# A recommender tower: pairwise field products made for two tiles of samples at a time

### What is the reference?

```python
# B = 2048 samples, 32 fields, 64 numbers to an embedding, 496 pairs of fields (i < j)
e = stack([tbl_f[ids[:, f]] for f in range(32)], axis=1)        # gathered rows: 2048 x 32 x 64
p, q = e[:, ROW_IDX], e[:, COL_IDX]                             # the two fields of each pair
z = einsum('bne,hne,bnh->bn', p, kernel, q)                     # kernel: 64 x 496 x 64, fp32
h = concatenate([z, dense_ctx], axis=1)                         # 496 + 16 = 512
h = maximum(h @ W_top1 + b_top1, 0)                             # 512 -> 512
h = maximum(h @ W_top2 + b_top2, 0)                             # 512 -> 256
y = h @ W_top3                                                  # 256 -> 1
```

### What was edited?

Two tiles are worked on together, in 64 steps. An upright slot is done once for each of the two tiles. A turned slot is split into two steps, each with eight pairs of fields for the 256 samples of both tiles: its weights are the same matrices, but each is loaded once for 256 columns. E, eT, z and psZ are laid out for pairs, psZ is filled and emptied twice per pair of tiles (half of the columns of z for both tiles), the MLP always takes 256 samples, and the first gathers fetch the fields of both tiles, group by group. The order of the slots and the shares of VectorE, ScalarE and GpSimd in the sums are set anew.

```diff
-TURNED_RING = 8
+TURNED_RING = 6
-ORDER = ("first second",
-         "turned0 cross0 cross0 turned0 first second",
-         "turned0 cross1 turned1 cross0 cross0 turned1 cross1 turned0 first second",
-         "cross0 cross1 turned2 cross0 turned1 turned2 cross0 cross1 turned2 cross0 turned1 turned2 first second")
+ORDER = ("f00 f00 t01 s00 t01 s00 c01 c01 c01 t01 c01 t01 f11 s11 t02 f11",
+         "t02 s11 c12 t12 c12 t12 c02 c02 c02 t12 c02 t02 t12 c12 t02 c12",
+         "f22 t23 f22 t23 s22 s22 c03 c03 t13 c03 t23 c03 t23 t13 c13 c13",
+         "c03 t13 c03 t13 t23 c03 t23 c03 c13 c13 t23 f33 t23 s33 s33 f33")
...
-HALVED_SHARE = {12: 7, 14: 7, 21: 7, 24: 7}
-HALVED = (7, 14, 19, 24, 27)
-HALVED_FROM = 2
+HALVED_SHARE = {15: 7, 26: 7, 31: 8, 19: 5, 28: 7, 11: 5}
+HALVED = (1, 3, 5, 8, 10, 13, 15, 18)
+HALVED_FROM = 1
...
-    MLPS = [(0,)] + [(2 * x - 1, 2 * x) for x in range(1, TILES // 2)] + [(TILES - 1,)]
...
-        E = sb("E", [P, 2, NF, D], F32)
-        eT = sb("eT", [P, 2, NF // 2, P], F32)
+        E_low = sb("E_low", [P, 2, 2, NF // 2, D], F32)
+        E_high = sb("E_high", [P, 2, NF // 2, D], F32)
+        eT = sb("eT", [P, STACKS, 2 * P], F32)
...
-            for f in range(GF, NF):
-                gather(0, f)
-                if f % PAUSE_AFTER == PAUSE_AFTER - 1:
-                    keep_apart(f // PAUSE_AFTER)
...
+            pool.wait_ge(idx_second, 16)
+            first = [(0, 1, f) for f in range(GF)]
+            first += [(g, b, f + x) for g in range(1, GROUPS) for f in range(0, GF, 2) for b in (0, 1) for x in (0, 1)]
+            for n, (g, b, f) in enumerate(first, GF):
+                gather(0, g, b, f)
+                if n % PAUSE_AFTER == PAUSE_AFTER - 1:
+                    keep_apart(n // PAUSE_AFTER)
...
-                    nc.vector.tensor_tensor(place_turned(t, s).rearrange("p (q b) -> p q b", b=P),
-                                            T[:, s_ring(t, s), :].rearrange("p (q b) -> p q b", b=P),
-                                            eT[:, u, j:j + 1, :].broadcast_to([P, 2 * GS, P]), ALU.mult).then_inc(mult_done, 1)
+                    nc.vector.tensor_tensor(place_turned(t, n).rearrange("p (q b) -> p q b", b=2 * P),
+                                            T[:, s_ring(t, n), :].rearrange("p (q b) -> p q b", b=2 * P),
+                                            eT[:, GS * h + a:GS * h + a + 1, :].broadcast_to([P, GS, 2 * P]), ALU.mult).then_inc(mult_done, 1)
...
                 if kind == "turned":
-                    for m in range(GS):
+                    for y in (0, 1):
+                        m = 2 * b + y
                         for x in (0, 1):
                             rows = slice(x * D, x * D + D)
-                            last = nc.tensor.matmul(T[:, s_ring(t, s), x * BANK + m * P:x * BANK + (m + 1) * P],
-                                                    kst[rows, at + m * P:at + (m + 1) * P], eT[rows, t % 2, GS * g + m, :],
+                            last = nc.tensor.matmul(T[:, s_ring(t, n), x * BANK + y * 2 * P:x * BANK + (y + 1) * 2 * P],
+                                                    kst[rows, at + m * P:at + (m + 1) * P], eT[rows, GS * g + m, :],
                                                     start=True, stop=True)
```

More of the change, by code:

```diff
@@ L16 @@
 GS = GF // 2
+QUAD = 32
 T_RING = 3
 SHARED_RING = 6
-TURNED_RING = 8
+TURNED_RING = 6
 BURST = 2
 SUM_LAG = 6
-LAST_SUM_LAG = 3
-QUAD = 32
-ORDER = ("first second",
-         "turned0 cross0 cross0 turned0 first second",
-         "turned0 cross1 turned1 cross0 cross0 turned1 cross1 turned0 first second",
-         "cross0 cross1 turned2 cross0 turned1 turned2 cross0 cross1 turned2 cross0 turned1 turned2 first second")
+LAST_SUM_LAG = 4
+ORDER = ("f00 f00 t01 s00 t01 s00 c01 c01 c01 t01 c01 t01 f11 s11 t02 f11",
[3 rows of a table added]
+KIND = {"f": "first", "s": "second", "t": "turned", "c": "cross"}
 PAUSE_AFTER = 4
@@ L54 @@
-LAST_STEP = {('l1', 0): (1, 10), ('l1', 1): (1, 13), ('l1', 2): (1, 18), ('l1', 3): (1, 20), ('l2', 0): (1, 21), ('l2', 1): (1, 26), ('l3', 0): (1, 28)}
+TR_STEP = (-14, -10, -6, -3, 6, 8, 24, 26)
+Z_STEP = (39, 69)
+MLP_STEP = {('l1', 0): 76, ('l1', 1): 81, ('l1', 2): 86, ('l1', 3): 95, ('l2', 0): 99, ('l2', 1): 107, ('l3', 0): 110}
+LAST_STEP = {('l1', 0): 76, ('l1', 1): 80, ('l1', 2): 86, ('l1', 3): 95, ('l2', 0): 101, ('l2', 1): 108, ('l3', 0): 111}
 def plan(fields):
-    slots = []
-    for h in range(fields // GF):
-        f = [GF * h + x for x in range(GF)]
[L60 to L71, removed]
-            else:
[L74 to L77, removed]
@@ new lines, in plan @@
+    slots, order, made, going = [], [], [0] * (fields // GF), {}
+    for word in " ".join(ORDER).split():
+        kind, g, h = KIND[word[0]], int(word[1]), int(word[2])
+        if word in going:
+            order.append((going.pop(word), 1))
+            continue
+        f = [GF * h + x for x in range(GF)]
+        if kind in ("cross", "turned"):
+            a = made[h] // h
+            made[h] += 1
+            new, old = f[2 * a:2 * a + 2], [GF * g + x for x in range(GF)]
+            if kind == "cross":
+                halves = [[(new[x], j) for j in old] for x in (0, 1)]
+            else:
+                halves = [[(i, j) for i in old[x::2] for j in new] for x in (0, 1)]
+        elif kind == "first":
+            a, halves = GS - 1, [[(i, j) for i in (f[x], f[x + 2]) for j in f[4:8]] for x in (0, 1)]
+        else:
+            a, halves = GS - 1, [[(f[i + 4 * k], f[j + 4 * k]) for k in (0, 1) for i, j in ((2, 1), (0, 2), (0, 3))],
+                                 [(f[i + 4 * k], f[j + 4 * k]) for k in (0, 1) for i, j in ((1, 0), (3, 1), (3, 2))]]
+        going[word] = len(slots)
+        order.append((len(slots), 0))
+        slots.append(((kind, g, h, a), halves))
@@ L80, in bank_of @@
+    return slots, order
 def bank_of(kind, x):
@@ L98, in runs, with z_columns @@
     return out
-def z_columns(slots, dense):
-    turned = [s for s, ((kind, *_), _) in enumerate(slots) if kind == "turned"]
+def z_columns(slots, order, dense):
+    turned = [x for x in order if slots[x[0]][0][0] == "turned"]
     cross = [s for s, ((kind, *_), _) in enumerate(slots) if kind == "cross"]
-    piece = [QUAD * x + len(turned) for x in range(4 * P // QUAD)]
-    rest = QUAD - len(turned)
+    own = len(turned) // 2
+    piece = [QUAD * x + own for x in range(4 * P // QUAD)]
     columns = []
     for s, ((kind, _, h, _), halves) in enumerate(slots):
-        n = len(halves[0]) + len(halves[1])
         if kind == "turned":
-            k = turned.index(s)
-            columns.append([q % 4 * P + (k % 2 * 2 + q // 4) * QUAD + k // 2 * 2 + j for q in range(n // 2) for j in (0, 1)])
+            at = []
+            for x in (0, 1):
+                for m in range(GS):
+                    k = turned.index((s, m // 2))
+                    p, k = k // own, k % own
+                    at += [(2 * p + m % 2) * P + (k % 2 * 2 + x) * QUAD + k // 2 * 2 + j for j in (0, 1)]
+            columns.append(at)
         elif kind == "cross":
             k = cross.index(s)
[L115 to L119, removed]
-        else:
-            columns.append(list(range(piece[4 * h] + GF, piece[4 * h] + GF + n)))
+            at = piece[k // 3 * 4 + k % 3]
+            columns.append(list(range(at, at + 2 * GF)))
+        else:
+            spare = [piece[4 * h + x] + 2 * GF + y for x in ((0, 1) if kind == "first" else (2,)) for y in range(GS)]
+            at = piece[4 * h + 3] + (0 if kind == "first" else GF)
+            columns.append(list(range(at, at + GF)) + spare)
     dense_at = [piece[4 * b + 3] + 2 * GF + y for b in range(4) for y in range(dense // 4)]
@@ L135, in dlrm_tower @@
     M1, M2 = H1 // P, H2 // P
-    SLOTS = plan(NF)
-    NS = len(SLOTS)
+    SLOTS, ORDERED = plan(NF)
+    NK, NS = len(SLOTS), len(ORDERED)
     SIZE = [len(halves[0]) + len(halves[1]) for _, halves in SLOTS]
[L139 to L143, removed]
@@ L144, in dlrm_tower @@
-    assert sorted(sum(Z_COLUMNS, DENSE_AT)) == list(range(KC * P))
[L145 to L152, removed]
+    K_AT = [sum(SIZE[:s]) for s in range(NK)]
@@ new lines, in dlrm_tower @@
+    KINDS = [SLOTS[s][0][0] for s, _ in ORDERED]
+    UPRIGHT = [n for n in range(NS) if KINDS[n] != "turned"]
+    TURNED = [n for n in range(NS) if KINDS[n] == "turned"]
+    Z_COLUMNS, DENSE_AT = z_columns(SLOTS, ORDERED, DC)
+    assert NS == 2 * NK and sum(SIZE) == NP and NP + DC == KC * P and KC == 4 and 2 * D == P and B % (4 * P) == 0
+    assert sorted(sum(Z_COLUMNS, DENSE_AT)) == list(range(KC * P))
+    assert len(TURNED) % (2 * BURST) == 0 and BURST % 2 == 0 and DC % KC == 0 and len(UPRIGHT) % 2 == 0 and SHARED_RING % 2 == 0
@@ new lines, in whole @@
+    def whole(blocks):
+        return 1 + max(n for n, at in enumerate(UPRIGHT) if min(Z_COLUMNS[ORDERED[at][0]]) // P < blocks)
+    STEPS = PAIRS * NS
+    of = [SLOTS[s][0] for s, _ in ORDERED]
```

(185 more changed lines are left out.)

285 lines of the change are left out of this document (135 added, 150 removed).

### What does the profiler show before the change?

The page is one execution under the profiler, slowest core; times in us unless marked ns, Lnnn a source line. Parts: engine busy times, 40 slices in busy tenths (PEclk is TensorE's granted clock), DMA queues, the critical chain, the costliest instruction groups (busy, mean ns, idle before and its releaser), DMA issues.

```text
span 794.3 us, 21477 instructions
## 1 busy us (share of the span) xinstructions
PE 754.2 (95%) x6940; PEld 477.6 (60%) x6940; DVE 701.8 (88%) x680; ACT 696.8 (88%) x5393; POOL 569.9 (72%) x597
## 2 busy tenths in 40 slices
PE   2888999999999999999999999999999999999997
PEld 1545566565665566666666566656566656666665
DVE  1698899999989999899899999899998998999874
ACT  0597898989999898998989899998989989899875
POOL 7777777777878777787777777777776877777010
PEclk9999999999999999999999999999999999999999
DMA  3871111111111111011110111111111111101000
GB/s 89 263 223 28 28 28 29 23 27 24 25 24 24 24 25 26 22 24 26 24 25 22 27 23 24 25 26 24 25 25 24 23 25 26 25 22 23 2 1 1
DMA packets 33138, 28.29 MB, mean 36 GB/s; under 512 B 19705, under 2 KB 20738, under 8 KB 33026
## 3 DMA queue, kind: packets, MB, share of 16 engines
q0 software_dynamic: 16384, 16.81, 9.4%
q1 hardware_dynamic: 16642, 10.11, 4.5%
HBM read 26.87 MB, written 0.01 MB: 34 GB/s over the span
## 4 chain that ended last, share of the span: by engine, by line
PE 74%; ACT 11%; DVE 6%; issue 5%; POOL 3%; DMA 1%; DVEq 0%; POOLq 0%
PE T L631 31%; PE T L619 16%; PE psE L580 11%; PE psZ L647 10%; ACT prod L435 10%; PE psE L567 4%; POOL E L364 3%; DVE prod L505 2%; DVE prod_t L487 1%; DVE z L530 1%; DVE prod L508 1%; PE psZ L575 1%; DMA E<-tbl,idx 1%; ACT eT L408 1%; PE T L663 0%
## 5 line engine op out<-in xcount | busy, mean ns | idle before, releaser
L435 ACT ACTIVATE prod<-prod 128x64 f32<-128x64 f32 x2621 | 626.6, 243 | 7.9 <-DVE prod L505 6.2
L364 POOL DMA_INDIRECT E<-tbl,idx x512 | 485.1, 948 | 167.4 <-issue 109.4
L435 ACT ACTIVATION_READ_ACCUMULATOR prod<-prod 128x1 f32 x2621 | 497.5, 190 | 0.0
L631 PE MATMUL T<-kst,eT 64*128 64x512 f32 (+3 forms) x2304 | 345.6, 422 | 12.4 <-issue 5.1
L505 DVE TENSOR_TENSOR prod<-T,E 128x1024 f32<-128x1024 f32 x192 | 231.3, 1215 | 29.7 <-PE T L631 27.7
L487 DVE TENSOR_TENSOR prod_t<-T,eT 128x1024 f32<-128x1024 f32 x192 | 232.1, 1216 | 17.8 <-PE T L619 17.8
L619 PEld LDWEIGHTS T<-eT,kst 64*128 64x128 f32 x3072 | 193.5, 189 | 87.3 <-issue 37.9
L631 PEld LDWEIGHTS T<-kst,eT 64*128 64x128 f32 x2304 | 170.0, 190 | 92.3 <-issue 60.4
L619 PE MATMUL T<-eT,kst 64*128 64x128 f32 x3072 | 209.5, 278 | 1.8 <-issue 1.2
L530 DVE TENSOR_REDUCE z<-prod 128x16 f32<-128x1024 f32 (+5 forms) x161 | 138.8, 870 | 2.4 <-POOL prod L374 2.4
L374 POOL TENSOR_TENSOR prod<-prod 128x384 f32<-128x384 f32 (+2 forms) x71 | 79.7, 1122 | 40.0 <-DVE prod L505 26.2
(11 more groups left out here) (38 smaller groups left out, 88.1 us busy)
## 6 DMA issues: line engine op xcount, KB each, us to landing
E<-tbl,idx POOLq DMA_INDIRECT x512, 2.4
kst<-K_T SPq DMA_DIRECT2D x28, 256.0 KB, 3.1
w<-W_top SPq DMA_DIRECT2D x1, 1024.0 KB
kst<-K_T SPq DMA_DIRECT2D x4, 192.0 KB, 4.5
w<-W_top SPq DMA_DIRECT2D x1, 512.0 KB
z<-dense_ctx SPq DMA_DIRECT2D x16, 8.0 KB
idx<-ids SPq DMA_DIRECT2D x1, 240.0 KB
y_out_dram<-y SPq DMA_DIRECT2D x7, 1.0 KB
```

Of the source, the lines that this page charges most:

```text
L364: nc.gpsimd.indirect_dma_start(out=E[:, u, f, :], out_offset=None, in_=tables[f], in_offset=bass.IndirectOffsetOnAxis(ap=idx[:, t, f:f + 1 ...
L435: last = nc.scalar.activation(x, x, ACT.Copy, accum_out=z[:, t % 2, Z_COLUMNS[s][m]:Z_COLUMNS[s][m] + 1])
L631: last = nc.tensor.matmul(T[:, s_ring(t, s), bank + m * D:bank + (m + w) * D], eT[rows, t % 2, i // 2, :], kst[rows, at + m * D:at + (m + ...
```

### How fast was the old version?

| | |
|---|---|
| time of the runs | 795.8 us |
| profiled execution's own time | 796.15 us |
| its span | 794.3 us, granted TensorE clock 0.998 |
| TensorE busy (matmuls) | 754.2 us, 95% |
| TensorE busy (weight loads) | 477.6 us, 60% |
| VectorE busy | 701.8 us, 88% |
| ScalarE busy | 696.8 us, 88% |
| GpSimd busy | 569.9 us, 72% |
| chain that ended last | TensorE 74%, ScalarE 11%, VectorE 6% |
| VectorE idle before its products, waiting for TensorE | 17.8, 27.7, 22.9 and 9.7 us (the four kinds of slot) |

### What was predicted before the run?

The prediction took TensorE to set the pace in the steady part and gathers to pace the start. It summed 795.8 - 17 (turned slots) + 12 (start) = 791 us, range 779 to 806, with faster at 0.57.

### Did it help?

Run time went up by 1.5%.

The changed kernel takes 808.0 us (median of 7 runs) against 795.8 us: a ratio of 1.0149, 95% interval 1.0138 to 1.016. It is slower by 12.2 us. The profiled execution has a span of 806.2 us, against 794.3 us.

The account below looks back on a forecast made before the run.

Parts of the forecast that it names:

- gain of 17 us in the steady part: Steady part: turned slots with eight instructions of 256 columns instead of sixteen of 128 save 0.09 us each, 192 slots.
- loss of 12 us at the start: Start: waiting on gathers at one per 1.35 us leaves the kernel some eight slots behind, about 1.5 us each.
- the first turned product: Start: it needs the twentieth gather instead of the tenth, so comes near 36.7 us instead of 23.18 us.
- twelve slots by about 53 us: Start: slots follow the gathers through the second group of fields, twelve by the 32nd gather, near 53 us.
- from there on there is enough work again: After the second group of fields, near 53 us: no further loss, since every field serves two tiles.
- TensorE paces the steady part: Steady part: TensorE, at 95% of the span, sets the pace; VectorE, busy 702 us, is not in the way.
- one MLP pass fewer against a longer last pass: MLP: passes fall from nine to eight, taken to pay for the longer last one of 256 samples; nothing counted.
- The way to the other side: Turned slots: halved weight loads may give nothing, leaving the start loss alone, 807 us; slower was given 0.35 overall.

### Why was the prediction wrong?

**The main cause.** The prediction set a gain of 17 us in the steady part against a loss of 12 us at the start, and came to 791 us. The kernel became slower (808.0 against 795.8 us) because the first pair of tiles needs twice the gathers before its work is done, and GpSimd issues them at one per 1.25 to 1.65 us: 64 for the first pair, the last at 88 us, then back to back those for the second pair, whose first 48 take until 148 us. Slots and transposes waited for them, and 23 us were lost by the end of the fourth tile. With the 32 fields of the first pair's second tile brought in by plain transfers instead, and the new layout, order and shares in place, the kernel took 788.2 us, and the fourth tile ended 0.9 us behind the kernel before instead of 22.8 us. The loads of the matrices moved forward with that, but in the changed kernel each of them whose landing the trace shows (30 of 32) had landed 11 us or more before its slot's first product began. Without the short memsets between the first gathers, the last gather of the first pair started 5.9 us earlier, the fourth tile ended 5.9 us earlier, and the kernel took 800.9 us. So without the loss at the start the change would be worth 7.6 us (788.2 against 795.8 us), if the fields could be had that way: the plain transfers fetch fixed rows, not the samples' own.

**The start was seen, but only its first half: 12 us forecast, 23 us measured.** VectorE makes 512 products, one for each slot of 16 pairs of fields and 128 samples, or of 8 pairs and 256 samples; 64 of them are two tiles, and the loss is the time by which the same product begins later than in the kernel before. The prediction put the first turned product near 36.7 us, and it came at 34.1 us; it expected twelve slots by about 53 us, and the twelfth product came at 54.5 us; it took the loss to be some 12 us once the second group of fields was there, and from the 15th to the 27th product it was 11.5 to 14.1 us. The step that failed is the next one, "from there on there is enough work again". It looked at how many slots the fields that had come would feed, and not at when GpSimd would be done: its queue was already late for the second pair when the first pair's gathers ended. Between the 41st and the 93rd product the loss grew from 9.5 to 25.0 us. TensorE takes its queue in order, so a transposition that waits for a gather holds the slots behind it, though their fields have come: at 151.11 us one had waited 2.26 us for a gather started at 148.43 us, and the two slots behind it needed only fields whose last gather had started at 128.43 us. In the first 160 us TensorE waited 15.7 us for gathers at its transposes, against 3.4 us before.

**The clock added to it.** TensorE's granted clock fell while it waited. In the changed kernel, from 43.8 to 48.2 us TensorE did little but two transposes, and the granted clock was 0.52 from 46 to 48 us and 0.50 from 48 to 52 us: the lower level, 1.2 GHz. Timeline of TensorE there:

```profile
47.19 0.47 PE L603 MATMUL psE<-ident,E_low 128*128 128x128 f32 x1 [1.28 <-DMA E_low<-tbl,idx]
48.18 2.08 PE L657 MATMUL T<-eT,kst 64*128 64x256 f32 x8 [0.52 <-issue]
50.02 1.94 PE L669 MATMUL T<-kst,eT 64*128 64x512 f32 x4
```

The turned slot takes 1.84 us from start to start instead of 0.97. Five of the ten stretches of 20 us from 10 to 210 us show a mean of 0.90 to 0.93; one of them did before (0.91), and none with the plain transfers. Worked out from these means, TensorE was at the lower level for some 17 us, and as an estimate at most half of that, 8 to 9 us, can be lost to it, against 1.8 us before. The start is not in these means: the trace records a clock only from 33.0 us in the kernel before and from 35.8 us in the changed one, and until then slots take up to 2.0 us in both. The Trainium skill's page "TensorE: Matmul & The Clock Gate" (HAM oscillation) tells of a kernel in which waits for data let the clock fall, so that the next work starts at the low clock; this trace agrees. How the 23 us divide between the clock and the waits beyond that estimate was not measured; the plain transfers take both away.

**The gain was mis-sized: 17 us forecast, 3.4 us measured.** The prediction took a turned slot to cost 0.12 us more than a cross slot (0.98 against 0.86 us from start to start) because of its sixteen weight loads, and expected 0.09 us of it back in 192 slots. With the instructions of the turned slots cut back to 128 columns in the changed kernel, it took 811.4 us, so the halved instructions are worth 3.4 us. The two readings had been taken at unlike places. The turned slot was followed by the sums into psZ, and the cross slot by another slot of 64 rows. A slot next to matmuls of 128 rows (the sums into psZ, the transposes, the MLP) takes about 0.1 us longer, whatever its kind: cross slots too show 0.96 us there and 0.86 us elsewhere. At like places a slot of sixteen instructions takes 0.89 us and one of eight 0.86 us, so there were 0.03 us to gain. The kernel before shows the 0.89 us too, at 35 turned slots between two cross slots; one of them stands just ahead of the rows that the prediction read, and lasts to the cross slot at 299.71 us:

```profile
298.81 1.06 PE L619 MATMUL T<-eT,kst 64*128 64x128 f32 x16
```

The weight loads had been nearly hidden all along: within a slot, instructions on rows 0 to 63 and 64 to 127 alternate, the sixteen loads of 0.19 us each (3 us in sum) go on beside the matmuls in a slot of 0.89 us, and half as many of them save 0.03 us. The Trainium skill's "TensorE: Matmul & The Clock Gate" (Part 3, The mechanism) states that weight loads overlap with matmuls under way only where their row groups differ. That agrees with both numbers, the cheap loads within a slot and the 0.1 us at a change to 128 rows, but what makes the 0.1 us was not tried by itself. The steady part gained 1.22 us a pair of tiles, and 0.57 us of it go with the halved instructions; which of the order, the shares and the layout gave the other 0.65 us stays open.

**VectorE is not where the gain went.** The prediction held that TensorE paces the steady part. With half of each 64 numbers left out of those of VectorE's sums that GpSimd had not halved, the kernel took 802.7 us, 5.4 us less; VectorE's busy time fell by 3.9 us in 94 us, a pair of tiles became 0.9 us shorter, and TensorE was then busy for 93.9 of 94 us, against 93.1. So that held, with about 1% lost to waits for VectorE.

**The end came out better, not even.** The prediction set one MLP pass fewer against a longer last pass and counted nothing. From the 449th product, with which the last two tiles begin, the changed kernel is 4.7 us shorter. From the 481st to the last product it takes 43.5 us against 51.5 us. In that stretch the kernel before ran all three layers of the MLP of the pair before, the first of them in four groups of 1.9 us; the changed kernel has only the second and third there. The tail after the last product is 3.0 us longer (15.6 against 12.6 us). No run tried the end by itself.

**The way to the other side had the right time by luck.** The prediction's strongest case against itself, that the halved weight loads give nothing, gave 807 us, from a start of 12 us and no gain at all. It was nearly right on the loads. But what was measured is a start of 23 us, 6.1 us back in the ten tiles after the fourth and 4.7 us at the end, and that these come out near its 12 us is chance.

### What carries over to other kernels?

When a change makes a step use data of two tiles, look at the engine that fetches them and write down when its queue ends, with the second round included: here the queue that was late for the first pair was late for the second as well. Time a slot from start to start only against a slot that has like neighbours, and take the shortest of many such places; one pair of rows can show the neighbour's cost for the slot's own. If the layout for pairs is wanted, two ways out suggest themselves, neither of which was run with the samples' own rows: to bring in the first pair's fields over more than one queue, or to order the first pair tile by tile.

### What did the runs show of the hardware?

- A gather on GpSimd (128 rows of 256 B) is busy for 0.95 us, and from its start to the start of the next one it takes 1.25 us, with a short memset between them 1.65 us.
- Sixteen weight loads and the matmuls of 128 columns on them take 0.89 us where halves of 64 rows alternate, and eight loads with matmuls of twice the columns 0.86 us.
- A slot of 64-row matmuls next to matmuls of 128 rows takes about 0.1 us longer (0.96 against 0.86 us for a cross slot), and with such matmuls on both sides 0.2 us (1.06 us).
- While TensorE waited for gathers, its granted clock fell to 0.50 (1.2 GHz), and a turned slot took 1.84 instead of 0.97 us.
